# Reordering the drain between attention and the expert blocks, with one root on GpSimd, other PSUM banks and a scan for the block count

## The diff under test

On TensorE the drain's list has another order: the transposes of group 2 come before the new ranks of group 1, a gate product of the shared expert stands ahead of them, and 2 dummy products instead of 4 and 2 instead of 6 are run. The root of group 1 is a power on GpSimd instead of a square root on ScalarE, and needs no reciprocal. The logits of group 1 go to bank 5 and its ranks to bank 6. GpSimd adds the batches 4 to 7 (`rest`) after its eight scatters. On VectorE the slots of group 0 come before the last division, the running block count is one scan, and all four `shared_hidden` come after the starts and expert indices.

```diff
 
         sh_gate = (bank[2], bank[3], bank[1], bank[7])
         sh_up = (bank[0], bank[4], bank[0], bank[4])
-        rank_of = (bank[1][:, 0:HG * E], bank[7][:, 0:2 * E], bank[6][:, 0:2 * E])
+        rank_of = (bank[1][:, 0:HG * E], bank[6][:, 0:2 * E], bank[6][:, 0:2 * E])
 
         def copy_v(half):
...
             g.memset(minus_half[:], -0.5).then_inc(dispatch_made, 1)
             g.memset(region[:], 0.0).then_inc(pool_step, 1)
             g.memset(tri[:], 1.0).then_inc(pool_step, 1)
-            g.memset(upto[:], 1.0).then_inc(pool_step, 1)
-            pool.wait_ge(pool_step, base + 3 * STEPS + 3)
+            pool.wait_ge(pool_step, base + 3 * STEPS + 2)
             g.iota(region[0:1, :], pattern=[[B * P, E]], base=0, channel_multiplier=0,
                    allow_small_or_imprecise_dtypes=True).then_inc(dispatch_made, 1)
             g.affine_select(out=tri[:], in_=tri[:], compare_op=ALU.is_ge, fill=0.0, base=-1,
                             pattern=[[1, P]], channel_multiplier=-1).then_inc(dispatch_made, 1)
-            g.affine_select(out=upto[:], in_=upto[:], compare_op=ALU.is_ge, fill=0.0, base=0,
-                            pattern=[[1, E], [-1, E]], channel_multiplier=0).then_inc(dispatch_made, 1)
-            pool.wait_ge(dispatch_made, 8)
+            pool.wait_ge(dispatch_made, 7)
 
             def v_part(half, k):
...
                     g.indirect_dma_start(out=slot_rows, out_offset=bass.IndirectOffsetOnAxis(slot[:, b:b + 1], 0),
                                          in_=rows[:, b, :], in_offset=None).then_inc(rows_stored, 16)
 
-            for b in range(HB, B - 1):
-                rest(b)
+            b0, b1 = GROUPS[1]
+            pool.wait_ge(var_ready, 1)
+            g.tensor_tensor(rstd[:, b0:b1], var_eps[:, b0:b1], minus_half[:].broadcast_to([P, b1 - b0]), ALU.pow
+                            ).then_inc(row_step, 1)
             pool.wait_ge(slots_filled, 16 * (E + 1))
             for grp in range(3):
                 scatter_rows(grp)
-            rest(LAST)
+            for b in range(HB, B):
+                rest(b)
 
             pool.wait_ge(out_filled, 16 * 3)
             for j in range(BLOCKS):
...
             h_copy(5)
             feature_copy(6)
             tanhs(0)
-            root(1)
+            nc.scalar.activation(table_probe[:], ident[:, 0:1], ACT.Sqrt)
             h_copy(6)
             feature_copy(7)
             features(1, bank[4])
...
                 b0, b1 = GROUPS[grp]
                 pe.wait_ge(xfT_ready[grp], 1)
                 for b in range(b0, b1):
-                    last = mm(bank[(1, 1, 5)[grp]][:, E * b:E * b + E], xfT[:, b, :], router_sb[:], start=True, stop=True)
+                    last = mm(bank[(1, 5, 5)[grp]][:, E * b:E * b + E], xfT[:, b, :], router_sb[:], start=True, stop=True)
                 last.then_inc(logit_mm, 1)
 
             def known_ranks(grp, into):
...
                     for b in range(HB - 1):
                         norm_transpose(0, b, bank[0])
                 transposes(t)
+                if t == B * G - 1:
+                    norm_transpose(0, HB - 1, bank[0]).then_inc(ln_mm, 1)
                 if t >= 2:
                     weighted(t - 2)
                 b = due(t, 8)
...
                 b = due(t, 11)
                 if b is not None:
                     h_product(b)
-            norm_transpose(0, HB - 1, bank[0]).then_inc(ln_mm, 1)
             o_transpose(6)
             pe.wait_ge(shift_done, B * G)
-            keep_going(4)
+            keep_going(2)
             logits(0)
             weighted(B * G - 2)
             y_product(6)
-            weighted(B * G - 1)
             pe.wait_ge(ffn_in, 32)
             shared(0, 0, 0)
-            shared(0, 0, 1)
+            weighted(B * G - 1)
             h_product(6)
-            pe.wait_ge(dispatch_made, 8)
+            pe.wait_ge(dispatch_made, 7)
             pe.wait_ge(hot_ready, 1)
             known_ranks(0, rank_of[0])
             new_ranks(0, rank_of[0])
+            shared(0, 0, 1)
             shared(0, 1, 0)
             shared(0, 1, 1)
             o_transpose(7)
...
             norm_transposes(1, bank[4])
             shared(1, 0, 1)
             h_product(7)
-            pe.wait_ge(slot_ready, 1)
             logits(1)
             shared(1, 1, 0)
             shared(1, 1, 1)
+            pe.wait_ge(slot_ready, 1)
+            shared(2, 0, 2)
+            pe.wait_ge(h_ready, B)
             known_ranks(1, rank_of[1])
+            norm_transposes(2, bank[5])
             new_ranks(1, rank_of[1])
-            shared(2, 0, 2)
-            pe.wait_ge(x2_ready, B)
-            norm_transposes(2, bank[5])
-            pe.wait_ge(h_ready, B)
+            shared(3, 0, 2)
+            logits(2)
+            pe.wait_ge(slot_ready, 2)
             known_ranks(2, rank_of[2])
             for b in range(6):
                 counted(b)
-            logits(2)
             shared(2, 0, 3)
-            pe.wait_ge(slot_ready, 2)
-            shared(3, 0, 2)
             pe.wait_ge(hot_ready, 3)
             counted(6)
             counted(LAST)
...
                                   down_sb[:, E, ch, :], start=(ch == 0), stop=(ch == FC - 1))
                 last.then_inc(sh_out_mm, 1)
                 if half == 1:
-                    keep_going(6)
+                    keep_going(2)
             _, expert_of = nc.values_load_multi_w_load_instructions(
                 expert_index[0:1, :], engines=[mybir.EngineType.PE], min_val=0, max_val=E - 1,
                 skip_runtime_bounds_check_because="the kernel takes the minimum with E - 1 of a count")
...
                 dve.wait_ge(moments_done, b1)
                 v.tensor_scalar(var_eps[:, b0:b1], mv[:, b0:b1, 1], LN_EPS, None, ALU.add).then_inc(var_ready, 1)
 
+            def inverse_root(grp):
+                b0, b1 = GROUPS[grp]
+                dve.wait_ge(root_done, grp - 1)
+                v.reciprocal(rstd[:, b0:b1], rstd[:, b0:b1]).then_inc(rstd_ready, 1)
+                dve.wait_ge(rstd_ready, grp - 1)
+
             def normalize(grp):
                 b0, b1 = GROUPS[grp]
-                dve.wait_ge(root_done, grp)
-                v.reciprocal(rstd[:, b0:b1], rstd[:, b0:b1]).then_inc(rstd_ready, 1)
-                dve.wait_ge(rstd_ready, grp)
                 for b in range(b0, b1):
                     v.tensor_scalar(rows[:, b, 0:P], h_sb[:, b, :], mv[:, b, 0:1], rstd[:, b:b + 1], ALU.subtract,
                                     ALU.mult).then_inc(normed[grp], 1)
...
                 b0, b1 = GROUPS[grp]
                 gs = slice(b0, b1)
                 shape = [P, b1 - b0, E]
-                logits = bank[(1, 1, 5)[grp]][:, E * b0:E * b1].rearrange("p (b e) -> p b e", e=E)
+                logits = bank[(1, 5, 5)[grp]][:, E * b0:E * b1].rearrange("p (b e) -> p b e", e=E)
                 dve.wait_ge(logit_mm, grp + 1)
                 v.tensor_reduce(best[:, gs], logits, AX.X, ALU.max).then_inc(best_ready, 1)
                 dve.wait_ge(best_ready, grp + 1)
...
             top(0)
             residual(6)
             choice(0)
+            scores_of(0)
             merge(7)
+            slots(0)
             denominators(7)
             divide(7)
-            scores_of(0)
-            slots(0)
+            dve.wait_ge(row_step, 2 * HB + 1)
             normalize(1)
             moments(6)
             residual(7)
             moments(7)
             variances(2)
             top(1)
+            inverse_root(2)
             normalize(2)
             choice(1)
             slots(1)
...
             top(2)
             choice(2)
             scores_of(2)
-            shared_hidden(0)
             slots(2)
-            shared_hidden(1)
 
             done(v.tensor_tensor(used[:], bank[6][0:1, 2 * E:3 * E].unsqueeze(2).broadcast_to([1, E, B]),
                                  fills[0:1, :].unsqueeze(1).broadcast_to([1, E, B]), ALU.is_gt))
             done(v.tensor_reduce(blocks[:], used[:], AX.X, ALU.add))
             v.tensor_scalar(gaps[:], blocks[:], -float(P), float(B * P), ALU.mult, ALU.add)
-            done(v.tensor_tensor(sums_to[:], blocks[:].unsqueeze(1).broadcast_to([1, E, E]), upto[0:1], ALU.mult))
-            done(v.tensor_reduce(end[:], sums_to[:], AX.X, ALU.add))
+            done(v.tensor_tensor_scan(end[:], blocks[:], floor[0:1, :, PARTS], 0.0, ALU.add, ALU.max))
             done(v.tensor_tensor(passed[:], end[:].unsqueeze(1).broadcast_to([1, BLOCKS, E]),
                                  block_no[0:1, :].unsqueeze(2).broadcast_to([1, BLOCKS, E]), ALU.is_le))
-            v.tensor_reduce(block_expert[:], passed[:], AX.X, ALU.add)
             done(v.tensor_tensor(skipped[:], passed[:], gaps[:].unsqueeze(1).broadcast_to([1, BLOCKS, E]), ALU.mult))
             done(v.tensor_reduce(skip[:], skipped[:], AX.X, ALU.add))
             v.tensor_tensor(row_start[:], skip[:], block_start[0:1, 0:BLOCKS], ALU.add).then_inc(starts_ready, 1)
```

(5 more changed lines are left out.)

## What the kernel has to compute

```python
def _L0_ffn_ref(hidden_states, ln_w, ln_b, router_w, gate_w, up_w, down_w, sh_gate, sh_up, sh_down):
    normed = _layernorm(hidden_states, ln_w, ln_b)
    xf = normed.reshape(-1, h)
    logits = xf @ router_w
    top_idx = jnp.argmax(logits, axis=-1)
    top_score = jax.nn.sigmoid(jnp.max(logits, axis=-1))
    def body(acc, ew):
        g, u, d, e = ew
        w = jnp.where(top_idx == e, top_score, 0.0)[:, None]
        xe = xf * w
        hmid = jax.nn.silu(xe @ g) * (xe @ u)
        return (acc + hmid @ d, None)
    routed, _ = jax.lax.scan(body, jnp.zeros_like(xf), (gate_w, up_w, down_w, jnp.arange(E)))
    shared = jax.nn.silu(xf @ sh_gate) * (xf @ sh_up) @ sh_down
    return hidden_states + (routed + shared).reshape(b, s, h)

x = x + attention(sinkhorn(x, r, c))            # 31 Sinkhorn steps, then 16 heads of width 8
x = x + _L0_ffn_ref(conditioned_product(x, cond), ...)   # the part above: 8 experts and a shared one
```

## Where the time went without the edit

| | |
|---|---|
| median of 3 runs | 231.77 us (231.55 to 231.95) |
| profiled execution | 232.66 us, span 230.9 us |
| TensorE matmul busy | 167.3 us (72%) |
| VectorE busy | 154.7 us (67%) |
| GpSimd busy | 135.3 us (59%) |
| ScalarE busy | 103.7 us (45%) |
| mean granted TensorE clock | 0.972 |

### One profiled run, no edit

How to read it: one execution, slowest core, us unless ns; L and a number is a source line. 1 busy time by engine, 2 the same in 40 slices (tenths; PEclk the granted TensorE clock), 3 DMA queues, 4 the chain that set the end, 5 groups by cost and what they waited for, 6 DMA issues and landing times.

```text
span 230.9 us, 7279 instructions
## 1 busy us (share of the span) xinstructions
PE 167.3 (72%) x2343; PEld 132.0 (57%) x2343; DVE 154.7 (67%) x544; ACT 103.7 (45%) x288; POOL 135.3 (59%) x292
## 2 busy tenths in 40 slices
PE   0215666666666666658989999999999799999920
PEld 0114555555555555547556667667667677888720
DVE  0496666666666766674798999999887474655400
ACT  4851000001100000004989999999975520565610
POOL 7253333333333333358948889999994640388883
PEclk9999999999999999999999999999999679999995
DMA  6992279999992000000000000000000105644442
GB/s 179 243 411 77 35 35 30 110 189 183 169 169 25 0 0 0 0 0 3 1 3 0 3 0 0 3 1 3 1 3 12 58 23 136 132 35 42 38 37 24
DMA packets 20639, 13.93 MB, mean 60 GB/s; under 512 B 1552, under 2 KB 20240, under 8 KB 20368
## 3 DMA queue, kind: packets, MB, share of 16 engines
q1 hardware_dynamic: 17168, 11.71, 29.3%
q0 software_dynamic: 2416, 1.52, 5.7%
q10 hardware_dynamic: 1040, 0.52, 0.8%
HBM read 6.98 MB, written 7.75 MB: 64 GB/s over the span
## 4 chain that ended last, share of the span: by engine, by line
PE 45%; issue 27%; POOL 16%; POOLq 4%; DVE 2%; DMA 2%; ACT 2%; SPq 1%; DVEq 0%; ACTq 0%
PE bank L729 11%; PE bank L740 5%; PE bank L834 4%; PE bank L966 3%; POOL u_now L415 3%; PE bank L943 3%; POOL u_diff L419 3%; PE bank L947 3%; POOL u_diff L417 3%; POOL u_prev L424 3%; PE bank L755 2%; DMA modT_sb<-modT_dram 2%; PE bank L920 2%; PE bank L705 2%; POOLq L413 2%
## 5 line engine op out<-in xcount | busy, mean ns | idle before, releaser
L690 PE MATMUL bank<-inv,kr 128*128 128x1 bf16 (+1 forms) x744 | 24.9, 166 | 22.6 <-DVE inv L1023 16.7
L488 POOL TENSOR_TENSOR probsT<-probsT 128x512 f16<-128x512 f32 x32 | 37.1, 1160 | 6.4 <-ACT probsT L310 6.2
L558 ACT ACTIVATE moved_each<-bank 128x8 f32<-128x8 f32 x31 | 5.5, 178 | 76.3 <-PE bank L699 76.3
L690 PEld LDWEIGHTS bank<-inv,kr 128*128 128x128 bf16 x744 | 22.3, 104 | 25.2 <-DVE inv L1023 19.2
L310 ACT ACTIVATE probsT<-bank 128x512 f16<-128x512 f32 x64 | 34.9, 611 | 0.0
L729 PE MATMUL bank<-kT_head,qT_group 128*128 128x512 f32 x64 | 33.6, 610 | 0.7 <-DVE shifted L1069 0.7
L525 POOL DMA_INDIRECT out_dram<-block_out,block_rows x15 | 23.5, 1567 | 14.8 <-ACT block_out L665 11.7
L415 POOL TENSOR_TENSOR u_now<-r_sb,inv 128x8 f32<-128x8 f32 x31 | 7.2, 231 | 41.4 <-DVE inv L1023 39.6
L740 PEld LDWEIGHTS bank<-ident,probs 128*128 128x128 f32 x128 | 15.8, 141 | 16.5 <-issue 10.7
L690 PE MATMUL bank<-inv,kcT 128*128 128x1 bf16 (+1 forms) x744 | 24.3, 166 | 0.0
L1018 DVE TENSOR_TENSOR_SCAN sums<-bank,floor 128x32 f32<-128x32 f32 x62 | 13.9, 224 | 15.2 <-PE bank L690 15.2
(11 more groups left out here) (186 smaller groups left out, 351.2 us busy)
## 6 DMA issues: line engine op xcount, KB each, us to landing
slot_rows_dram<-block_rows SPq DMA_DIRECT2D x8, 520.0 KB, 13.6
gu_sb<-gate_up_dram SPq DMA_DIRECT2D x1, 2304.0 KB, 10.0
down_sb<-down_dram SPq DMA_DIRECT2D x1, 1152.0 KB, 12.3
block_rows<-slot_rows_dram SPq DMA_DIRECT2D x15, 65.0 KB, 2.0
out_dram<-zero_row_dram SPq DMA_DIRECT2D x1, 960.0 KB, 37.9
x_sb<-x_dram SPq DMA_DIRECT2D x2, 256.0 KB, 4.5
xT_sb<-xT_dram ACTq DMA_DIRECT2D x1, 512.0 KB, 4.9
out_dram<-y_sb SPq DMA_DIRECT2D x2, 256.0 KB, 2.7
```

Of the source, the lines that this page charges most:

```text
L488: g.tensor_tensor(probsT16[:, t % RING, 1], probsT[:, t % RING], probsT16[:, t % RING, 0], ALU.subtract).then_inc(split_done, 1)
L690: last = mm(out[:, COLS * b:COLS * b + PARTS - k], upper(matrix[:, k, b, :]), upper(inv[:, side, 0:PARTS - k, b:b + 1]).rearrange("p k b - ...
```

## Timing with the edit

Run time went up by 0.57%.

| | before | after |
|---|---|---|
| median of 18 runs | 231.50 us (230.65 to 232.48) | 232.89 us (231.57 to 234.13) |
| ratio to before | | 1.0057, 95% interval 1.0036 to 1.0078 |
| profiled execution | 232.66 us, span 230.9 us | 233.47 us, span 231.3 us |
| mean granted TensorE clock of that execution | 0.972 | 0.973 |

The change makes the kernel about 1.3 us slower. First the stretches of the changed kernel, with the columns of the earlier trace rows; the clock is the column before the DMA share.

The account below looks back on a forecast made before the run. TensorE was taken to bound the drain and blocks: gains of 1.3 and 3.4 us against losses of 1.7 and 3 us came out even; with 0.4 us for shorter waits, it forecast 0.4 us slower, 232.2 us, range 229.1 to 234.2.

Parts of the forecast that it names:

- idling more: Before the second half's up products: TensorE stands idle about 3 us, counted as 1.7 us more idling than before.
- new fall: In the drain, with TensorE idle before the up products: the clock falls, costing up and down products about 3 us.
- old fall: Just after TensorE's wait for group 1's one-hots: half clock for most of 8 us goes, winning 3.4 us.
- the dummies: Four fewer dummy products at the end win about 0.9 us, two fewer at the start some 0.4 us.
- Earlier slots and loads: In the drain: group 2's slots, and so scatters and starts, come 2 to 3 us forward.
- The pace of the blocks: Behind the drain: TensorE paces the blocks, so what the drain gains or loses is passed on whole.

## Looking back

### Why the prediction of a slightly slower kernel came out, and which of its terms were wrong

**The main cause.** VectorE's four `shared_hidden` were moved behind the block starts and expert indices. TensorE's up products of the second half wait for the first of them, so TensorE stands idle for 2.73 us; the granted clock then falls to half (mean 0.60 and 0.55 over the 8 us from 184 us on) just when the up and down products of the shared expert have to run. With 12 dummy products in that wait, and nothing else changed, the clock stayed at full and the kernel took 230.58 us instead of 232.89 us: 2.3 us are the fall of the clock alone, more than the 1.3 us by which the change is slower. Over the runs, too, the mean clock was 0.983 or more in all ten with these dummies, and 0.974 or less in 14 of the 18 of the changed kernel. The same move of `shared_hidden` alone in the kernel before made that one 1.8% slower, 235.74 us.

**How near the forecast was, and how far by luck.** It said 0.4 us slower; 1.3 us were measured. The loss was forecast for the right reason, but its smallness is in part luck. The largest gain in the sum, 3.4 us, was all but absent. With measured sizes the terms of the sum give some 2 us of loss or more (an estimate: 1.6 us of idling more and 2.3 us of a new fall, against at most 0.7 us of the old fall and the 1.3 us priced for the dummies), and gains that it hadn't counted brought that back to 1.3.

**Idle stretch and new fall: right in kind and nearly in size.** The prediction derived about 2.9 us of idle TensorE from the durations of the starts, the indices and one `shared_hidden`; the trace has 2.73. It expected a new fall at a price of 3 us; 2.3 were measured. It took this from the end of the kernel before, where the clock falls after TensorE's last products. The Trainium skill, TensorE: Matmul & The Clock Gate, section "What's actually happening", says that the gate knows two levels, 2.4 and 1.2 GHz, and isn't reset when a kernel starts, so that the moment of a change varies from run to run. The traces agree with the levels (stretches of 2 us wholly inside a fall show 0.50, those wholly outside 1.00), and the changed kernel's runs spread over 2.6 us, with mean clocks of 0.966 to 0.981.

**The gain from the old fall: wrong, and the largest error.** The prediction credited the change with 3.4 us for a fall over 180 to 188 us that it takes away, by multiplying the low clock with the length of the stretch. With 5 dummies in the wait of 1.17 us ahead of it, the kernel before kept its clock in the trace and took 231.36 us, a ratio of 0.9994 (0.9971 to 1.0017). So the term is at most 0.3% or 0.7 us of the median. Two things in the record go with that. The work sped up ran into the next wait, 1.31 us for the expert indices instead of 0.28, so that between the two traces the first block came only 1.4 us sooner. And the traced execution was one of the slower ones of the kernel before: 15 of 19 others had a mean clock of 0.981 or more against its 0.972, and took 230.94 us in the median where the other four took 232.58. As most runs of the same code don't have the whole fall, by their mean clock, it is not shown that the wait alone brings the fall about. A fall in one trace is not a fall in the median.

**The dummies: right as far as measured.** Four fewer at the end and two fewer at the start were priced at 1.3 us. From the end of the down products to VectorE's first copy for a block the trace of the kernel before has 1.51 us and that of the changed kernel 0.71, so the four are worth 0.8 us where 0.9 were forecast. Putting all six back made the changed kernel 0.6% slower, about 1.4 us, a difference that isn't clear of the noise; the two at the start have no measurement of their own.

**Earlier slots and loads: right, and worth nothing here.** The loads of the blocks' rows leave 2.2 us sooner (188.29 against 190.51 us), as forecast, but the first transpose of a block starts at 194.81 us. TensorE, not the loads, is late.

**What was missed.** The 3.4 us that weren't there should have made the kernel slower still. The terms left out went the other way: with the clock held by the 12 dummies, the rest of the change is a gain of 0.4% (0.9959) even with `shared_hidden` deferred. How that splits between the transposes put ahead, the root on GpSimd and the scan wasn't measured. Another term wasn't seen at all: GpSimd's additions now run behind the scatters, right beside the expert indices. In the changed kernel they miss them by 1 us (the additions start at 186.75, the index ends at 185.75). With two of the four `shared_hidden` put back in their old place they meet: the index took 1.79 us instead of 0.16, TensorE idled 2.67 us, and the ratio was still 1.0026. With the additions moved ahead as well the index took 0.16 us and the ratio was 0.9896, 228.99 us. The Trainium skill, SBUF — State Buffer, section "SBUF: two separate sides", says that VectorE, for some of its forms, and GpSimd share a pair of SBUF ports, and that the one that starts first holds it for its whole instruction while the other stands. That the index was held up agrees with this; but its 1.79 us span three additions of about 0.45 us each and not one, so the length is left open.

**The pace of the blocks: wrong, without effect on the sum.** The prediction said that TensorE paces the 15 blocks. It is GpSimd, whose transfers add each block to the output: it waits for a block's result only 3 times in 15, and the chain that ended last in the changed kernel runs over these transfers,

```profile
215.69 1.55 POOL out_dram L523
217.25 0.30 issue
217.55 1.55 POOL out_dram L523
219.10 0.30 issue
219.41 1.55 POOL out_dram L523
```

1.86 us from one to the next, where TensorE's blocks come every 1.67 us. From the start of its first to that of its last such transfer GpSimd takes 26.2 us before (199.73 to 225.94) and 26.1 us after (200.77 to 226.83), so a delay of the first block is still passed on whole.

### What to carry to other kernels

When work of one engine is put off to let another chain run ahead, look for who waits for it, and count the idle time on TensorE twice: as a wait, and as a possible half clock over the products behind it. A few dummy products placed in that very wait tell the two apart; dummies elsewhere don't help and cost their own time. Before a low clock in one trace is priced, compare that execution's mean clock with the other runs of the same kernel, and follow the sped-up work to its next wait.

### What the runs showed of the hardware

- A VectorE instruction on 15 numbers went from 0.16 to 1.79 us while GpSimd ran elementwise additions of about 0.45 us each, and was at 0.16 us beside a GpSimd scatter. The like shows at `var_eps`, on 128x2 numbers, in the changed kernel: it took 0.88 us at 171.79 us, beside a subtraction of GpSimd that ended at the same moment (172.65 us), and 0.22 us later, at 178.59 us. In the kernel before it took 0.57 us beside that subtraction, and 0.17 us later.
- A wait of 1.17 us was followed by 7 us at half clock in one execution of the kernel before, while waits of 1.03 and 1.31 us in the traces of two other kernels were followed by none, and most runs of the kernel before had too high a mean clock (0.981 and more) for a fall of that length beside the one at the end. The length of one wait doesn't decide by itself.
